# A decoder layer with a selective scan: the loads of C move from SyncE's queue to ScalarE's

**Trace summary.** One profiled execution on the slowest core, in us unless ns is written; L12 is line 12 of the kernel. 1 busy time (PEld: TensorE's weight loads), 2 busy tenths in 40 slices (PEclk: granted clock), 3 DMA queues, 4 the chain that ended last, 5 costly groups with the idle time before them and its releaser, 6 DMA issues.

```text
span 1328.9 us, 24961 instructions
## 1 busy us (share of the span) xinstructions
PE 1011.2 (76%) x5667; PEld 611.6 (46%) x5721; DVE 923.7 (70%) x1688; ACT 632.9 (48%) x1131; POOL 709.0 (53%) x561
## 2 busy tenths in 40 slices
PE   3585789878997888889878888845630299999995
PEld 1232345545554555455545554544430156666662
DVE  4996877897778778977897788577767444444442
ACT  3556455556565555565555555434338422222221
POOL 0003777797879778977797788300007412222221
PEclk9777799999999999999999989876655599999998
DMA  9930677678776877687668776454173334444443
GB/s 341 280 96 29 210 242 237 197 217 250 237 206 205 245 227 217 213 249 228 200 217 247 226 215 203 169 185 164 51 267 150 136 69 80 81 79 79 79 80 40
DMA packets 139641, 237.36 MB, mean 179 GB/s; under 512 B 15088, under 2 KB 40176, under 8 KB 139616
## 3 DMA queue, kind: packets, MB, share of 16 engines
q1 hardware_dynamic: 131440, 218.38, 54.0%
q0 software_dynamic: 8176, 18.70, 7.1%
HBM read 195.16 MB, written 41.86 MB: 178 GB/s over the span
## 4 chain that ended last, share of the span: by engine, by line
PE 32%; POOL 16%; issue 16%; DVE 13%; DMA 13%; SPq 5%; ACT 3%; DVEq 1%; POOLq 1%; ACTq 0%
POOL hC L573 7%; PE bank L1239 6%; PE bank L1221 5%; PE bank L1222 5%; DMA Bs<-bc_rows 4%; DMA Cs<-bc_rows 4%; SPq L432 3%; DMA k_parts<-parts_b 3%; PE bank L1018 3%; DVE h L1395 2%; POOL slots_x L620 2%; POOL dBu L566 2%; DVE mx L1414 2%; PE bank L1209 2%; PE bank L1061 2%
## 5 line engine op out<-in xcount | busy, mean ns | idle before, releaser
L573 POOL TENSOR_TENSOR hC<-h,Cs 128x512 f32<-128x512 f32 x256 | 333.2, 1318 | 9.0 <-PE bank L1018 3.8
L1395 DVE TENSOR_TENSOR_SCAN h<-bank,dBu 128x512 f32<-128x512 f32 x256 | 307.3, 1209 | 6.7 <-ACT bank L769 6.3
L1018 PE MATMUL bank<-hC,identF 128*128 128x512 f32 x512 | 288.5, 652 | 8.4 <-ACT uy L757 7.9
L769 ACT ACTIVATE bank<-delta,negA 128x512 f32 (+1 forms) x256 | 175.8, 687 | 223.8 <-DVE h L1395 223.4
L566 POOL TENSOR_TENSOR dBu<-du,Bs 128x512 f32<-128x512 f32 x128 | 163.3, 1276 | 111.6 <-DMA Bs<-bc_rows 102.8
L627 POOL DMA_INDIRECT out<-e_y,ids x39 | 60.8, 1559 | 210.0 <-DMA out<-e_y,ids 132.1
L1061 PEld LDWEIGHTS bank<-vf,pT 128*128 128x128 f32 x1280 | 166.8, 191 | 1.7 <-issue 0.5
L1061 PE MATMUL bank<-vf,pT 128*128 128x33 f32 x1280 | 165.1, 265 | 0.9
L818 ACT ACTIVATE pT<-bank,cqk 128x512 f32<-128x512 f32 (+3 forms) x256 | 131.0, 524 | 68.4 <-PE bank L1049 47.3
L1377 DVE TENSOR_TENSOR dBu<-bank,Bs 128x512 f32<-128x512 f32 x128 | 86.6, 676 | 97.4 <-DMA Bs<-bc_rows 97.3
L1221 PE MATMUL bank<-wg,e_xT 128*128 x468 | 141.3, 315 | 0.0
(11 more groups left out here) (243 smaller groups left out, 1790.5 us busy)
## 6 DMA issues: line engine op xcount, KB each, us to landing
Bs<-bc_rows SPq DMA_DIRECT2D x256, 256.0 KB, 4.3
Cs<-bc_rows SPq DMA_DIRECT2D x256, 256.0 KB, 4.1
slots_x<-zeros SPq DMA_DIRECT2D x1, 10081.5 KB, 50.6
e_x<-slots_x SPq DMA_DIRECT2D x39, 258.5 KB, 3.6
q_st<-q_parts SPq DMA_DIRECT2D x64, 128.0 KB, 3.2
k_st<-k_parts SPq DMA_DIRECT2D x64, 128.0 KB, 4.7
wg<-in_wg_t SPq DMA_DIRECT2D x8, 704.0 KB, 8.8
wu<-in_wu_t SPq DMA_DIRECT2D x8, 704.0 KB, 9.3
```

Source lines behind the costliest of these rows:

```text
L573: nc.gpsimd.tensor_tensor(hC[:, n % NHC], h[:, n % NH], Cs[n % NCC][:], ALU.mult).then_inc(hC_done, 1)
L769: nc.scalar.activation(ps_dA[(n + 2) % NDA][:], delta[:, nx % 2], ACT.Exp, scale=negA[:, nx % NG, (n + 2) % NST:(n + 2) % NST + 1]).then_i ...
L1018: mm(ps_y[:], identF[:], hC[:, n % NHC], start=n == 0, stop=n == NST - 1, skip_group_check=True).then_inc(y_acc, 1)
L1395: v.tensor_tensor_scan(h[:, n % NH], ps_dA[n % NDA][:], dBu[:, n % NDB], 0.0, ALU.mult, ALU.add).then_inc(scan_done, 1)
```

**Timings so far.**

| what | before |
|---|---|
| median of 3 runs (lowest to highest) | 1327.57 us (1326.19 to 1329.67) |
| the profiled execution: its own time; its span | 1330.75 us; 1328.9 us |
| granted TensorE clock, mean | 0.892 of full speed |
| busy: TensorE / VectorE / GpSimd / ScalarE | 1011.2 / 923.7 / 709.0 / 632.9 us |
| TensorE, VectorE, GpSimd, ScalarE busy in 560 to 620 us | 54.02, 45.35, 47.12, 36.66 of 60 us |
| loads of B and of C: issue to landing, median | 4.3 us and 4.1 us |

**Computes.**

```python
delta = softplus(dt_proj_w @ dt_lo + dt_proj_b)
A = -exp(A_log)
def step(state, xs):
    d_t, B_t, C_t, u_t = xs
    dA = exp(d_t[..., None] * A)
    state = state * dA + (d_t * u_t)[..., None] * B_t[:, None, :]
    y_t = einsum('ben,bn->be', state, C_t)
    return (state, y_t)
x = x + attention(layernorm(x))
x = x + ssm(ctx_1024, layernorm(x))      # y + D*u, gated by silu(z)
x = x + experts(layernorm(x))
```

**Patch.** ScalarE issues the load of C of n + 2 as the first thing of its step n, after a wait for hC of n - 2, and before the wait for the scan and its dA of n + 2. SyncE keeps the loads of B, the stores and the stacks. Before the main stage ScalarE waits for the stores of B and C to DRAM. ScalarE loads C also in the last two steps of the last turn (two loads that nothing uses), so SyncE waits for those once at the end of the main stage.

```diff
                     if not (last and n + NBB >= NST):
                         wait_dBu(sp, it, n)
                         load_B((n + NBB) % NST, (it + (n + NBB) // NST) // NG)
-                    if not (last and n + C_AHEAD >= NST):
-                        sp.wait_ge(hC_done, it * NST + n + C_AHEAD + 1)
-                        load_C((n + C_AHEAD) % NST, (it + (n + C_AHEAD) // NST) // NG)
-
                     if last:
                         continue
...
             load_turn(TURNS - 1, True)
+            for k in range(C_AHEAD):
+                sp.wait_ge(d_C[k], (TURNS * (NST // NCC) + 1) * 16)
...
             take_xd(NB - 1)
+            act.wait_ge(d_rows[0], 16)
+            act.wait_ge(d_rows[1], 16 * (NB - 1))
             act.wait_ge(d_zero, 16)
...
                         act.wait_ge(dt_done, it + 2)
+                    k = n + C_AHEAD
+                    act.wait_ge(hC_done, it * NST + k + 1)
+                    apart(act, act_steps)
+                    act.dma_start(Cs[k % NCC][:], bc_rows[(it + k // NST) % TURNS // NG, NST + k % NST:NST + k % NST + 1]
+                                  .broadcast_to([P, S])).then_inc(d_C[k % NCC], 16)
                     act.wait_ge(scan_done, it * NST + n + 2 - NDA + 1 + NDB)
                     nx = it if n < NST - 2 else it + 1
```

**Effect.** New time over old: 1.0071, so slower.

The changed kernel is slower by 0.7%: the ratio to the kernel before is 1.0071, with a 95% interval of 1.0051 to 1.0090.

What follows compares the result with a forecast made beforehand. TensorE was taken to set the pace in steps 8 to 15, with VectorE busy throughout steps 0 to 6. The sum was 1327.6 - 8 + 2 + about 1 = 1323 us, range 1306 to 1342.

Steps and rivals of the forecast that it cites:

- The waits of VectorE and GpSimd for B shrink to a half or less: At each turn's end, both engines wait for B about 6 us a turn each; most waits should halve or better.
- Little of that lies on the path, about 8 us: TensorE's waits for late products, about 0.5 us a turn, limit the gain: over 16 turns 8 us at most.
- About 2 us for the new waits at the start: At the start, the new waits cost about 2 us once.
- ScalarE's issue runs beside its activations or in slack: In each ScalarE step, the issue takes about 0.4 us, mostly beside activations or in slack before TensorE needs exponentials.
- The strongest way to the other side: the wait for a product, about 1.2 us a turn: ScalarE's wait delays dA and exponentials; 1.2 us reaching TensorE once a turn gives 1347 us; chance of slower 0.27.

**Why the prediction was wrong.**

The prediction was 1323 us, a gain of 0.3%; measured was a loss of 0.71% (interval 0.51% to 0.90%). The main cause of the loss is the new wait on ScalarE. Before it loads C at the top of a step, ScalarE must see GpSimd's product hC of four states earlier done, and dA (which VectorE's scan needs) and the two exponentials of the attention in that step stand behind the wait. At the end of a turn GpSimd makes the product late, because it waits for a load of B first. ScalarE's exponentials then come late, and TensorE, which sets the pace in steps 8 to 15, waits for them: 13.6 us over the run in its matmuls by the values, where it was under 1 us before. The second halves of the turns (steps 8 to 15) grew by 17.4 us in all, and the first halves shrank by 8.6 us.

- *The waits of VectorE and GpSimd for B shrink to a half or less.* Half right. VectorE's wait for B fell from 97.3 to 41.8 us over the run, GpSimd's only from 102.8 to 79.5 us. SyncE now comes to the reload of the next turn's k before k's own store to DRAM has landed, and waits for it: 59.3 us over the run, 16.5 before. The loads of B of the next turn still stand behind that reload. In the changed kernel with the reload alone moved two steps later, the two waits were 12.6 and 33.5 us.
- *Little of that lies on the path, about 8 us.* The size came out, but by luck, as the place was wrong. The gain was put down to products that reach TensorE late, and that wait, one of its weight loads, rose instead (7.1 to 11.3 us over the run). It is the first halves of the turns (steps 0 to 7) that became shorter, by 8.6 us. The prediction said from one turn that VectorE had made up its wait by TensorE's first scores; in some turns before it came back from its wait for B only after them. In the kernel before, the chain that ended last shows one such turn (start us, us, what): B lands at 622.2 us, and the first maxima start at 624.15, 0.7 us after the turn's first score matmul at 623.49.

```profile
615.54 6.64 DMA Bs<-bc_rows
...
623.02 1.00 DVE h L1395
624.03 0.07 issue
...
624.15 0.59 DVE mx L1414 x2
```

  That this is where the gain comes from is not shown. This first half took 24.0 us, where after the change none took over 22.9; but TensorE's granted clock was also lower in it, 0.91 from 623.5 to 642.8 us, where the next turn had 1.00 in the same steps. Two other long first halves before, at 757.8 us (24.6 us) and 803.3 us (23.7 us), began with VectorE waiting for the scores. How the 8.6 us divide stays open.
- *About 2 us for the new waits at the start.* In the profiles the main stage begins 1.2 us later.
- *ScalarE's issue runs beside its activations or in slack.* Right for the second halves. A kernel that adds an issue in each step and no wait for a product left them at 321.9 us (321.4 before) and was 0.33% slower in all (interval 0.01% to 0.65%), so at most a part of the loss can be the issue's.
- *The strongest way to the other side: the wait for a product, about 1.2 us a turn.* This is what happened, and leaving it out of the sum is the step that failed. The second halves grew by 17.4 us in 15 turns, 1.16 us each. Put together afterwards from the two profiled runs, the sum with it, 1327.6 - 8.6 + 1.2 + 17.4, is 1337.6 us, close to 1327.57 x 1.0071 = 1337.0. The price given for that way, 1347 us, left out the gain. It was named for the product of state 11; all 12 waits in the 13.6 us lie in step 15, where ScalarE waits for the product of state 13. The trace of before had it: at the end of each of the first 15 turns, the product of state 13 ended 1.2 to 2.9 us after dA of step 15 had begun. One of them, in which the first of three products ends at about 623.4 us:

```profile
621.15 0.69 ACT L769 ACTIVATE bank<-delta,negA 128x512 f32 x1
...
622.20 3.72 POOL L573 TENSOR_TENSOR hC<-h,Cs 128x512 f32<-128x512 f32 x3
```

  A wait put in front of dA turns each of them into a delay of what stands behind it on ScalarE.

Three runs show the cause from both sides. The wait alone, added to the kernel before with no load moved, made it 2.6% slower, with 25.5 us of the values' waits. The changed kernel with the wait and the load put behind the exponentials of the step ran at 0.9952 of the kernel before. The changed kernel with its wait left in place, and only the reload of k two steps later so that B and the products come in time, ran at 0.9951. In both the values' matmuls wait for no exponential, though ScalarE issues as many loads as in the changed kernel. About 3.8 of the 17.4 us are not in those waits. The last six value matmuls of a turn account for 2.3 of them: from their start to the next turn's first scores the 15 turn ends took 12.4 us in all, 10.1 before. In three of them, behind waits of 1.12, 1.65 and 2.64 us, the granted clock was 0.59, 0.71 and 0.50, where it was 1.00 in all 15 before. The remaining 1.5 us were not traced.

That ScalarE works in strict order is what the Trainium skill says of it too (PSUM — Partial Sum Buffer, section "Engine vs sequencer instructions"); the delay of dA and the exponentials behind the wait is that rule at work. The trace agrees with it: in the turn that lost most, dA and the exponential of step 15 started 0.6 and 1.4 us after the load of C behind the wait was issued, not ahead of it.

**What to carry to other kernels.**

A load is moved to another engine's queue together with its wait. Before it is put on a computing engine, compare when the awaited thing ends with when that engine now starts what will stand behind the wait; where the first is later, even in one step of sixteen, put the wait behind the urgent work, or make the awaited thing earlier. A gain in one half of a loop and a loss in the other can nearly cancel, so cut the loop in two in both traces before looking for a single cause.

**What the runs showed of the hardware.**

- An issue on ScalarE's queue took 0.34 us, like SyncE's 0.33 us, and could run while an activation was under way: in the kernel after, the load at 675.89 us was issued during the exponential of 675.66 to 676.11. Where ScalarE had nothing in hand, the load at 674.22 was followed by dA only at 674.84, 0.62 us later.
- A second queue did not make the loads land sooner by more than 0.2 us. The median from issue to landing was 4.3 us for B and 4.1 us for C before, with one queue, and 4.1 and 4.2 us after, with two. The Trainium skill says that loads issued by different engines share the same 16 DMA engines, so that a second issuer saves only the sequencer's time (DMA: Bandwidth & Descriptors, section "Issuing engines are not separate DMA queues"); these medians agree.
- TensorE's granted clock fell behind a long wait. In the kernel after, TensorE waited 2.64 us up to 676.17 us; the clock was 1.00 from 664.00 us to the start of the wait and 0.50, the level of 1.2 GHz, from 676.17 to 680.00 us. Six value matmuls took 1.49 us there, 0.81 us ahead of the wait. Behind two other waits, of 1.94 and 1.98 us, the granted clock over the last six value matmuls of the turn was still 1.00.
